# Moving the maximum units four places later and the turning of the shift into the middle of a phase

**Profiler page.** The page is one execution under the profiler, slowest core; times in us unless marked ns, Lnnn a source line. Parts: engine busy times, 40 slices in busy tenths (PEclk is TensorE's granted clock), DMA queues, the critical chain, the costliest instruction groups (busy, mean ns, idle before and its releaser), DMA issues.

```text
span 283.1 us, 5399 instructions; the slowest of 8 cores (282.0 to 283.1 us)
## 1 busy us (share of the span) xinstructions
PE 271.5 (96%) x1993; PEld 185.1 (65%) x1993; DVE 211.5 (75%) x568; ACT 186.3 (66%) x370; POOL 121.8 (43%) x132
## 2 busy tenths in 40 slices
PE   8989989999999999999999999999999889999993
PEld 2477956666766666765765676675455689888872
DVE  6379999998888978987987998895010265657995
ACT  1357305665776666866776567685999748988870
POOL 7295579525903921940760491150330060002451
PEclk9999999999999999999999999999999979999997
DMA  5346839712007006004301500300320000072001
GB/s 143 93 107 122 170 84 189 139 34 81 2 9 203 2 0 197 17 5 129 87 0 41 173 2 1 86 0 2 84 76 0 2 0 0 5 198 100 1 2 37
DMA packets 8837, 18.56 MB, mean 66 GB/s; under 512 B 1791, under 2 KB 4576, under 8 KB 8810
## 3 DMA queue, kind: packets, MB, share of 16 engines
q1 hardware_dynamic: 8810, 18.21, 25.3%
HBM read 11.07 MB, written 2.18 MB: 47 GB/s over the span
## 4 chain that ended last, share of the span: by engine, by line
PE 83%; DVE 9%; ACT 3%; issue 3%; POOL 0%; DVEq 0%; ACTq 0%; POOLq 0%
PE ps_s L521 20%; PE ps_y L602 17%; PE ps_a L569 12%; PE ps_m L569 5%; DVE max_x L1091 4%; PE ps_m L774 3%; PE ps_a L707 3%; PE ps_a L708 2%; PE ps_a L711 2%; PE ps_s L659 2%; PE ps_s L740 2%; PE ps_s L738 2%; PE ps_a L575 2%; PE ps_s L737 2%; ACT probs L922 1%
## 5 line engine op out<-in xcount | busy, mean ns | idle before, releaser
L1091 DVE TENSOR_REDUCE max_x<-ps_a 128x1 f32<-128x400 f32 (+1 forms) x188 | 98.0, 565 | 10.2 <-PE ps_a L569 10.1
L922 ACT ACTIVATE probs<-ps_s 128x512 f32<-128x512 f32 x154 | 80.7, 611 | 26.2 <-PE ps_s L521 25.7
L521 PE MATMUL ps_s<-q,kx 128*128 128x512 f32 x223 | 92.2, 427 | 0.1
L569 PE MATMUL ps_a<-kx,q 128*128 128x400 f32 (+1 forms) x188 | 68.0, 375 | 3.0 <-issue 1.9
L521 PEld LDWEIGHTS ps_s<-q,kx 128*128 128x128 f32 x223 | 41.1, 188 | 23.9 <-ACT probs L922 11.2
L1390 POOL TENSOR_SCALAR q<-q_rows,head_mask 128x512 fp32r<-128x512 f32 (+1 forms) x32 | 47.1, 1489 | 6.7 <-DMA q_rows<-q_parts 6.7
L569 PEld LDWEIGHTS ps_a<-kx,q 128*128 128x128 f32 x188 | 35.6, 190 | 11.8 <-issue 4.0
L1091 DVE TENSOR_REDUCE max_x<-ps_m 128x1 f32<-128x400 f32 (+1 forms) x68 | 38.4, 565 | 6.4 <-PE ps_m L569 6.4
L922 ACT ACTIVATE k_parts<-ps_s 128x512 f32<-128x512 f32 x69 | 36.5, 616 | 9.4 <-PE ps_s L521 9.2
L1401 POOL TENSOR_SCALAR_AFFINE_SELECT probs<-probs 128x512 f32<-128x512 f32 x11 | 7.0, 639 | 70.3 <-ACT probs L922 70.3
L602 PE MATMUL ps_y<-probs,v 128*9 128x256 f32 (+1 forms) x576 | 37.1, 380 | 0.1
(11 more groups left out here) (213 smaller groups left out, 434.6 us busy)
## 6 DMA issues: line engine op xcount, KB each, us to landing
ctx_in<-in_ffn_w SPq DMA_DIRECT2D x8, 512.0 KB, 4.2
kx<-k_rows SPq DMA_DIRECT2D x12, 232.1 KB, 3.5
kx<-k_parts SPq DMA_DIRECT2D x9, 232.1 KB, 4.5
k_rows<-up_lo SPq DMA_DIRECT2D x3, 512.0 KB, 9.2
q_rows<-q_parts SPq DMA_DIRECT2D x21, 64.0 KB, 2.6
q<-gate_rows SPq DMA_DIRECT2D x2, 512.0 KB, 6.4
probs<-gate_rows SPq DMA_DIRECT2D x2, 512.0 KB, 8.0
q<-shift_t SPq DMA_DIRECT2D x8, 64.0 KB
```

The costliest lines, as they stand in the source:

```text
L521: pe.matmul(out, chunk, rows, start=True, stop=True).then_inc(scores_ready, 1)
L569: mm = pe.matmul(out[:, 0:width], q_n[:, i, CROSS, qt * P:(qt + 1) * P], kx[:, g, k0:k0 + width], start=True, stop=True)
L922: act.activation(out, score_banks[score_bank(number)].rearrange("p (i n) -> p i n", n=width), ACT.Exp, scale=SCALE).then_inc(exp_done, 1)
L1091: nc.vector.tensor_reduce(out, src, AX_X, ALU.max).then_inc(unit_reduced, 1)
```

**Starting point.**

| | before |
|---|---|
| median of 3 (lowest to highest) | 289.0 us (286.16 to 313.5) |
| profiled execution, its own time | 284.85 us |
| its span, slowest core | 283.1 us |
| TensorE busy | 271.5 us (96%) |
| VectorE busy | 211.5 us (75%) |
| ScalarE busy | 186.3 us (66%) |
| granted TensorE clock, cores | 0.989 to 1.0 |

**Computes.**

```python
x = x + tanh(g_xattn) * xattn(layernorm(x), ctx)   # x 16x256x128, ctx 16x1601x64
x = x + tanh(g_ffn) * ffn(layernorm(x))            # 8 experts, top 2
# xattn, 16 heads of 8, per batch element:
q, k, v = heads(x @ Wq + bq), heads(x @ Wk + bk), heads(x @ Wv + bv)
y = softmax(causal(q @ k.T * scale)) @ v
qc, kc, vc = heads(x @ Wcq + bcq), heads(ctx @ Wck + bck), heads(ctx @ Wcv + bcv)
y = y + softmax(qc @ kc.T * scale) @ vc            # 256 queries x 1601 keys
return y @ Wp + bp
# ffn: router silu(x @ rw1 + rb1) @ rw2 + rb2, then per expert silu(x @ w1 + b1) @ w2 + b2
```

**Modification.** The lists of how many units lie at each place of the first two phases (`FIRST_UNITS_IN`) are shortened by four units in all, so that every later unit comes four places later. The places of the four own-token units within a group are moved by as many, and their order is turned round accordingly. The last unit of a group thus moves from place 5 of the second phase into place 0 of the third one, and the turning of the shift, with ScalarE's copy, moves from the head of the third phase to its place 5. `STEPWISE_FROM` stays phase 26, in which one unit now lies.

```diff
@@ -115,9 +115,9 @@
     OWN_UNITS = [("self", qt, i, 0) for qt in range(2) for i in (0, 2)]
     CROSS_UNITS, UNITS = UNITS, FIRST_UNITS + OWN_UNITS
     NU = len(UNITS)
-    OWN_AT = [2, 12, 20, 29]
+    OWN_AT = [8, 16, 25, 34]
     MIXED_UNITS = list(CROSS_UNITS)
-    for at, own in zip(OWN_AT, (OWN_UNITS[0], OWN_UNITS[2], OWN_UNITS[3], OWN_UNITS[1])):
+    for at, own in zip(OWN_AT, (OWN_UNITS[2], OWN_UNITS[3], OWN_UNITS[1], OWN_UNITS[0])):
         MIXED_UNITS.insert(at, own)
 
     def unit_at(n, u):
@@ -132,7 +132,8 @@
 
     UNITS_IN = [[1, 1, 1, 1, 1, 1, 1, 0, 2], [1, 1, 1, 1, 1, 1, 0, 0, 3],
                 [1, 1, 1, 1, 1, 1, 1, 0, 3], [1, 0, 0, 0, 1, 1, 1, 1, 3]]
-    FIRST_UNITS_IN = [[2, 1, 2, 1, 2, 1, 2, 1, 3], [2, 1, 1, 1, 1, 1, 1, 1, 3]]
+    FIRST_UNITS_IN = [[1, 1, 2, 1, 1, 1, 1, 1, 3], [1, 1, 1, 1, 1, 1, 1, 1, 3]]
+    SHIFT_AT = 5
     assert len(UNITS_IN) == PER_GROUP and sum(sum(counts) for counts in UNITS_IN) == NU
     UNITS_OF, given = [], NU + EARLY
     for phase in range(PHASES):
@@ -141,7 +142,8 @@
             UNITS_OF[phase].append([divmod(number, NU) for number in range(given, min(given + count, NU * NG))])
             given += count
 
-    STEPWISE_FROM = max(phase for phase in range(PHASES) if any(UNITS_OF[phase])) + 1
+    STEPWISE_FROM = max(phase for phase in range(PHASES) if any(UNITS_OF[phase]))
+    assert sum(map(len, UNITS_OF[STEPWISE_FROM])) == 1
 
     def turns_in_ring(n):
         return n < NG - 2
@@ -153,9 +155,9 @@
     RING += [("unit", 1, u) for u in range(AHEAD, EARLY)]
     for phase in range(PHASES):
         group, at = divmod(phase, PER_GROUP)
-        if at == 2 and group + 1 < NG and shift_in_ring(group + 1):
-            RING.append(("shift", group + 1, 0))
         for j in range(SLOTS + 1):
+            if at == 2 and j == SHIFT_AT and group + 1 < NG and shift_in_ring(group + 1):
+                RING.append(("shift", group + 1, 0))
             RING += [("unit", n, u) for n, u in UNITS_OF[phase][j]]
             if at == 0 and j == TURN_AT and group > 0 and turns_in_ring(group - 1):
                 RING.append(("turn", group - 1, 0))
@@ -832,9 +834,9 @@
             for p in range(PHASES):
                 done, at = divmod(p, PER_GROUP)
                 stepwise = p >= STEPWISE_FROM and (at < PER_GROUP - 1 or p == PHASES - 1)
-                if at == 2 and done + 1 < NG:
-                    shift_job(done + 1)
                 for j in range(SLOTS):
+                    if at == 2 and j == SHIFT_AT and done + 1 < NG:
+                        shift_job(done + 1)
                     for n, u in UNITS_OF[p][j]:
                         unit(n, u)
                     if at == 0 and j == TURN_AT and done > 0:
@@ -1040,9 +1042,9 @@
                 done, at = divmod(p, PER_GROUP)
                 if at == 0 and done > 0:
                     copy_y(done - 1)
-                if at == 2 and done + 1 < NG:
-                    shift_rows(done + 1)
                 for j in range(SLOTS):
+                    if at == 2 and j == SHIFT_AT and done + 1 < NG:
+                        shift_rows(done + 1)
                     exp(2 * p + 1 + j // GROUP, j % GROUP)
                     if done == GROUPS and at == 1 and j == HEADS_AT:
                         copy_heads(0)
```

**Estimate beforehand.** It took TensorE to bound the middle phases, with VectorE almost without a gap in phases 0 and 1. Terms -1.4 + 0.4 + 1.8 + 1.0 gave +1.8 us on the fast level, near 288; it predicted 289.5 us, 286 to 293.

**After the run.** Slower: a run takes 0.61% more time than it did.

| | before | changed |
|---|---|---|
| median | 286.0 us | 287.3 us |
| lowest | 285.06 us | 286.47 us |
| profiled execution, its own time | 284.85 us | 286.89 us |
| its span, slowest core | 283.1 us | 285.2 us |

These are 17 executions of each, three of those of the kernel before being the ones shown ahead of the prediction; their median of 289.0 us lay 3 us above the 286.0 us of all 17. The executions that lie far above the rest (313.5 and 299.38 us before, 302.23 us changed) have no part in the ratio. The ratio of the changed kernel to the kernel before is 1.0061, with a 95% interval of 1.0038 to 1.0084: it is slower by about 1.7 us (0.0061 of 286.0; the medians above lie 1.3 us apart), a difference that is clear of the noise and under 2%.

The account below looks back on a forecast made before the run.

Parts of the forecast that it names:

- The first two phases gain about 1.4 us: Phases 0 and 1: with four units and the shift taken out, they fall towards a later phase's 6.2 us, gaining about 1.4 us.
- Phase 25 costs 0.4 us for its added units: Phase 25: the units taken out early come back, nine for six, costing about 0.4 us more.
- the last group's late shift 1.0 us: Last group: shift turned near 200.2 us, landing near 203.9, for scores issued from about 202.4; about 1.0 us lost.
- Each of six third phases costs 0.3 us: Third phase of each group: units five to seven wait on their bank, about 0.3 us a group, 1.8 us in six.
- The sum, +1.8 us: Whole kernel: -1.4 + 0.4 + 1.8 + 1.0 = +1.8 us on the fast level of the three runs.
- the end: Phase 25's added units, 0.4 us, and the last group's late shift, 1.0 us: a loss of 1.4 us.
- The other side that the forecast named: Third phases absorb the shift, early gain is 2.7 us, end costs 1.4: 1.3 us faster, 286.7 us; no separate chance given.
- near 288: Whole kernel: given beside the +1.8 us sum on the fast level of the three runs; predicted time 289.5 us.

**Why the prediction was right in its parts and wrong in its time.**

The words used here: the shift is the small tile that corrects a group's scores by their maximum; it is turned by TensorE, copied by ScalarE and written into rows of q by a DMA. A group has four phases. A stretch is the time between two like marks in the trace, one a group, and the changed kernel's stretches are taken from 16 cores of two profiled executions.

**The main cause of the measured outcome** is phases 24 to 27, where the changed kernel takes 20.8 us on every core against 19.0 before. 1.1 us of it is the last group's shift: turned at place 5 of phase 26, it reaches q only after its first scores are due, TensorE waits 1.16 us for the transfer and ScalarE, the pacing engine there, stands idle 1.03 us. With the turn of the shift moved alone, and no unit, these phases took 20.1 us and the kernel 286.52 us, 0.37% over the kernel before. The other 0.7 us is the units that moved into phases 24 and 25 (12.96 us for 12.23, TensorE busy throughout). With the last group alone put back (its last unit in phase 25, its shift turned at the head of phase 26), the wait for the transfer was gone, phases 26 and 27 took 6.75 us as before, and the kernel took 285.66 us, level with the kernel before (0.07%, interval -0.1% to +0.23%). That is 1.2 to 1.5 us less than the changed kernel, of which its phases 24 to 27 account for 0.6 us.

What is the same on every core adds up to less than the kernel lost: -2.2 us up to the end of phase 1, +0.3 in phase 2, +0.7 in groups 1 to 5 and +1.8 in phases 24 to 27, or +0.6 us. About 1 us of the measured 1.7 is what differs from core to core, and it is named below but not shown by a run of its own.

Point by point:

- **The first two phases gain about 1.4 us by running nearer to a later phase's pace.** Right in mechanism, too small in size: they gained 2.2 us with what lies ahead of them. The forecast took phase 0 for 7.0 us, the window from 46 us on; from its first score to that of phase 1 it lasted 8.6 us and fell to 6.9. Phase 1 fell from 6.56 to 6.2 us, the pace that was named. With only the turn of the shift moved, the stretch up to group 0's mark stayed at 50.4 us, so the gain is the units'.
- **Phase 25 costs 0.4 us for its added units, and the last group's late shift 1.0 us.** Right in mechanism, both a little small: 0.7 and 1.1 us. On core 0 the copy was forecast near 201.2 and ran at 200.98; the scores were forecast to wait until near 203.9 and waited until 203.77.
- **Each of six third phases costs 0.3 us as units wait for their bank, 1.8 us in all.** Too large in size: the part that every core shows is 0.3 us in group 0's third phase (6.57 us at the least for 6.25), 0.24 us in each of groups 1 to 3, -0.30 in group 4 and +0.28 in group 5, together 1.0 us. That units wait for their bank shows in the trace; that this is the cost is argued only, for with the empty place of the third phase moved right behind the group's last unit, groups 1 and 3 gained 0.03 us of the 0.25.
- **Nothing was forecast for what differs between cores, and it has a part here.** In group 0's third phase VectorE's instructions for the next shift can fall beside GpSimd's weight split. One of them took 1.13 us for its usual 0.18 on one core, TensorE waited 1.34 us there, and the phase took 7.90 us; the median is 7.07. In the kernel before one such instruction took 1.22 us too, but the group's mark came only 0.5 us later for it. Group 2 lost up to 0.77 us more on some cores, with waits of TensorE of 0.2 to 0.5 us for the shift's transfer on six of the 16 cores, and of 0.55 to 0.65 us for ScalarE on four others. Group 5 lost 1.25 us more on 4 of 16 cores by VectorE's pair of row scalings. Behind group 7 the median is 0.5 us longer, where TensorE's granted clock fell to 1.2 GHz on 10 of 16 cores (before: 3 of 8). The time of the kernel is that of the slowest core, so one such core is enough.
- **The sum, +1.8 us, is close to the measured +1.7 us (1.1 to 2.4) by luck.** The early gain was sized 0.8 us too small and the third phases 0.8 us too large, and these cancel; the end was 0.4 us too small, and what differs between cores was left out. The other side that the forecast named, the full 2.7 us of early gain and no cost in the third phases, was nearer to the measured 2.2 us in its first half and missed in its second.
- **The step that failed is the level to which the sum was added.** The prediction put +1.8 us on a level "near 288" and came to 289.5 us (288 + 1.8 would be 289.8), only 0.5 us over the median of 289.0 us of the three executions it had. If 288 was meant as the sum on 286.16, no term carries it on to 289.5. That forecast says that the time hardly changes, and the kernel is slower by 0.61%, clear of its uncertainty. The level itself is 286.0 us over 17 executions; of the three, 286.16 us was the one near it, and the profiled execution at 284.85 us had pointed there. 286.0 + 1.8 would have been 287.8, for the 287.3 measured.

What stays open: why group 4 is 0.30 us shorter (TensorE's 0.6 us wait for the first batch element's residual, x_new, is gone from it, which fits, but no run isolates it); why TensorE waits for the transfer of the shift in group 2's stretch on some cores only; whether the later fall of the clock belongs to the change or to chance; and where the rest of the gain lies that the kernel with the last group put back shows beyond its 0.6 us.

**What to carry to other kernels.**

A schedule that is moved by a fixed number of places has to be followed to its last member: in most periods the work between the late shift and the scores it serves hid the chain of turn, copy and transfer, in group 2's it did so on some cores only, and in the last period, where that work had thinned out, it did so on none. A phase has to be measured from its first instruction to that of the next: a window of 7.0 us, taken for a phase of 8.6 us, made the early gain look 0.8 us smaller than it was. Before adding a sum of small terms to a time, settle that time: from three executions with 27 us between them the median was 3 us too high, more than the sum. And cut the trace of all cores at one mark a period; stretches that repeat to 0.02 us tell systematic costs from chance ones, which a single slowest core mixes.

**What the runs showed of the hardware.**

The same two VectorE instructions (tensor_scalar, 128x128, SBUF to SBUF) took together 0.89, 1.18, 1.57 or 2.53 to 2.61 us, by how they fell on GpSimd's. On one core of the changed kernel they started 0.77 us behind the start of GpSimd's instruction ahead and took 1.18 us (167.24 for 166.47), on another 0.76 us behind and took 2.53 us (166.70 for 165.94), on a third 0.77 us behind and took 2.53 us too (168.11 for 167.34). By the Trainium skill, page "SBUF — State Buffer", section "Who interferes with whom", a tensor_scalar of VectorE in a two-port mode and a GpSimd instruction take the port pair they share for the whole instruction, whichever issued first, and the other blocks. The trace agrees that one waits for the whole of the other: the long pair ends at 169.23, just behind GpSimd's tensor_tensor at 169.15, and a pair of 0.89 us was through before that one began. Which of the two issued first is not to be read from the recorded starts: the second instruction of the long pair starts at 167.80, ahead of the tensor_tensor at 167.88, and still ends behind it. The reductions from PSUM beside the same GpSimd instructions kept their 0.56 us.

The transfer of the shift, 64 KB from SBUF to SBUF, took 2.36 us from issue to landing on the slowest core (202.90 to 205.26) and on core 0 (from 201.28). By the Trainium skill, page "DMA: Bandwidth & Descriptors", section "Anatomy of one DMA — SWDGE (gpsimd) path", about 2.0 us of a transfer that GpSimd issues are fixed; this one is SyncE's, and its 2.36 us are of the same order.

TensorE's granted clock fell from 2.4 to 1.2 GHz late in the kernel on some cores of either kernel. On one core of the changed kernel the same matmuls (128x128 weights, 128x256 output) were issued every 0.21 us while it read 0.50 (233.59, 233.80, 234.02) and every 0.12 us behind it (236.15, 236.27, 236.38).
